# A 16-layer network on one core: 6 of 16 rows of a GpSimd multiply go to VectorE, and new turn tables

### Which function is being tuned?

```python
def _diff_attn(x, Wq, Wk, Wv, lq1, lq2, lk1, lk2, Wo, bo):      # H = 16 heads, D = 4
    b, n, d = x.shape
    scale = D ** (-0.5)
    q = (x @ Wq.T).reshape(b, n, H, D, 2).transpose(0, 1, 4, 2, 3).reshape(b, n, 2 * H, D) * scale
    k = (x @ Wk.T).reshape(b, n, H, D, 2).transpose(0, 1, 4, 2, 3).reshape(b, n, 2 * H, D)
    v = (x @ Wv.T).reshape(b, n, H, 2 * D).transpose(0, 2, 1, 3)
    att = jnp.nan_to_num(jnp.einsum('bnqd,bnkd->bnqk', q, k))
    att = jax.nn.softmax(att.astype(jnp.float32), axis=-1)
    lam = jnp.exp(jnp.sum(lq1 * lk1)) - jnp.exp(jnp.sum(lq2 * lk2)) + LAMBDA_INIT
    att6 = att.reshape(b, n, 2, H, 2, H)
    att2 = att6[:, :, 0, :, 0, :] - lam * att6[:, :, 1, :, 1, :]
    out = jnp.einsum('bnah,bhnd->bnad', att2, v)                # the change acts here
    out = _rmsnorm(out) * (1.0 - LAMBDA_INIT)
    return out.reshape(b, n, d) @ Wo.T + bo
```

### Which lines change?

VectorE multiplies rows 0 to 5 of the 16 rows of value products right behind the differences, in the same stage, and GpSimd rows 6 to 15, as before in its own stage. VectorE now also waits for its last subtraction before it goes on, since its own multiply reads the result. All four turn tables are replaced. Their lengths and their counts of ones stay those of the same stages; what changes is the order in which the two samples' stages are woven, throughout all 16 layers, and the number of slot 1's stages left over: from 3 to 1 on GpSimd, 5 to 2 on ScalarE, 6 to 2 on TensorE, 9 to 4 on VectorE.

The tables, cut to their first line each (the other lines are replaced in the same way):

```diff
 TURNS = {
-    "gpsimd": (3,
-        "0100110001001100010111101000110000101111111110100000000111111110011000100010000111111110100000000111"
+    "gpsimd": (1,
+        "0100110100001110100101110100000100011111111010000000011111111001100010000100011111111010000000011111"
...
-    "scalar": (5,
-        "1001110111010001000000001001011011101011101011011111001000011000010111001111110100001011110010110001"
+    "scalar": (2,
+        "1001110100100101000100000101110111110100100101111001000011000010111001111101001001011110010110001011"
...
-    "tensor": (6,
-        "0011111111000000000000010101010010001011101011101011011001101101111010110101000110001010111001001100"
+    "tensor": (2,
+        "0011110000011010001001000101110100101010101001011011010010101110101101010001100010101110010010101010"
...
-    "vector": (9,
-        "0000110011001010101111100100100110110100010011110011001000010001011110011001101111101110001101110011"
+    "vector": (4,
+        "0000110001111011010101100100100101101101100100110011001100000110110011110010010110011011010001111010"
...
```

The code:

```diff
@@ -511,7 +511,12 @@
                     dve.tensor_tensor(a3, e3[:, 0:16, 0:16], sm[:, 0:16].unsqueeze(2).to_broadcast([P, 16, 16]), ALU.mult)
                     dve_done(dve, dve.tensor_tensor(t3, e3[:, 16:32, 16:32],
                                                     sm[:, 16:32].unsqueeze(2).to_broadcast([P, 16, 16]), ALU.mult))
-                    dve.tensor_tensor(att, att, tmp, ALU.subtract).then_inc(*sig("att_ready", s).up())
+                    done(dve, "att_ready", dve.tensor_tensor(att, att, tmp, ALU.subtract), s)
+                    pv = prod.rearrange("p (a d h) -> p a d h", a=16, d=8)
+                    v = qkv[:, t * 384 + 256:t * 384 + 384].rearrange("p (h d) -> p d h", d=8)
+                    dve_done(dve, dve.tensor_tensor(pv[:, 0:MINE], att.rearrange("p (a h) -> p a h", h=16)[:, 0:MINE].unsqueeze(2)
+                                                    .to_broadcast([P, MINE, 8, 16]),
+                                                    v.unsqueeze(1).to_broadcast([P, MINE, 8, 16]), ALU.mult))
                 for s in (yield 22 + 18 * t):
                     qkv, prod, sc, ex, att, tmp, oa, mx, sm = L0a_buf(s)
                     dve.wait_ge(*sig("values_ready", s).next(dve))
@@ -539,6 +544,8 @@
                 dve_done(dve, dve.tensor_tensor(resid[s][:], resid[s][:], inner[s][:], ALU.add))
             yield from add_vector(dve, 55, resid, resid, b=2)
 
+        MINE = 6
+
         def L0a_gpsimd(pool):
             yield from two_rstds_gpsimd(pool, 1, 1e-5, 1e-5)
             for t in range(TT):
@@ -561,8 +568,9 @@
                     pool.wait_ge(*sig("products_used", s).next(pool))
                     pv = prod.rearrange("p (a d h) -> p a d h", a=16, d=8)
                     v = qkv[:, t * 384 + 256:t * 384 + 384].rearrange("p (h d) -> p d h", d=8)
-                    pool.tensor_tensor(pv, att.rearrange("p (a h) -> p a h", h=16).unsqueeze(2).to_broadcast([P, 16, 8, 16]),
-                                       v.unsqueeze(1).to_broadcast([P, 16, 8, 16]), ALU.mult)\
+                    pool.tensor_tensor(pv[:, MINE:16], att.rearrange("p (a h) -> p a h", h=16)[:, MINE:16].unsqueeze(2)
+                                       .to_broadcast([P, 16 - MINE, 8, 16]),
+                                       v.unsqueeze(1).to_broadcast([P, 16 - MINE, 8, 16]), ALU.mult)\
                         .then_inc(*sig("values_ready", s).up())
                 for s in (yield 22 + 18 * t):
                     pool.wait_ge(*sig("products_used", s).next(pool))
```

More of the change, by code:

```diff
@@ L79 @@
 TURNS = {
-    "gpsimd": (3,
-        "0100110001001100010111101000110000101111111110100000000111111110011000100010000111111110100000000111"
-        "11111000111010011010011001010011100010101010101010"),
-    "scalar": (5,
-        "1001110111010001000000001001011011101011101011011111001000011000010111001111110100001011110010110001"
[L85 to L89, removed]
@@ L99 @@
-    "vector": (9,
-        "0000110011001010101111100100100110110100010011110011001000010001011110011001101111101110001101110011"
[L101 to L106, removed]
+    "gpsimd": (1,
+        "0100110100001110100101110100000100011111111010000000011111111001100010000100011111111010000000011111"
+        "11100011101001101001100101001110010101100101100101"),
@@ new lines @@
+    "scalar": (2,
+        "1001110100100101000100000101110111110100100101111001000011000010111001111101001001011110010110001011"
+        "1100000000010111011110100101010111010100001100000101110111101010010101110101000101000000000111100001"
+        "1001111111000011110011010010010111011011101000000000100001001011111000101110110000000011111000001001"
+        "1010101011111110000001111101111011011101110010001010001100110011001101111010001110100000000111100001"
+        "0111111110000001111000011001111101111110010110100000100000001110000110111111100000111100110100100101"
+        "11011011110110100111000110010110100101"),
@@ new lines @@
+    "tensor": (2,
+        "0011110000011010001001000101110100101010101001011011010010101110101101010001100010101110010010101010"
+        "1001011011010010101110101101101101110000001001000101110100100110010010101101100110101101011101010001"
+        "1000010101110100100110010100101101100110101101011101100110010000011000000110110011101100110110110100"
+        "1010010110101010101001000100000000000000000010000100000100010010101101111111110101111111110111110111"
+        "0110011100110101010000100100101011010111010111100101101101010101000110100100110000001001001010010010"
+        "1001001101100100110110010011011011101111111101101111111101010000011000000101001101011101010111001010"
+        "1011110101110101110101001100100100000000011011001110110011011011010010100101101011111101010010101011"
+        "1001010100101011100100110101"),
@@ new lines @@
+    "vector": (4,
+        "0000110001111011010101100100100101101101100100110011001100000110110011110010010110011011010001111010"
+        "1100001010001111001001011001101101000111101000101011101010101001001001010001011011001111001000111000"
+        "1101110001111010110000100100111100100011100011011100011110100010100001011100100011000101001000110111"
+        "0000001111111111111111000000011010011100001010110001100010101000000100110001000000000011111111111110"
+        "1110011111111110000000111101101011010110100101000100110010001100100100000000000011111111111111110011"
+        "1111000001110101110001100011010001000100100100100011101100000011111111111111110000001101011100010100"
+        "001110111000110101110100010101110101000110110100"),
```

### What did one profiled run look like?

The page is one execution under the profiler, slowest core; times in us unless marked ns, Lnnn a source line. Parts: engine busy times, 40 slices in busy tenths (PEclk is TensorE's granted clock), DMA queues, the critical chain, the costliest instruction groups (busy, mean ns, idle before and its releaser), DMA issues.

```text
span 7883.6 us, 103861 instructions
## 1 busy us (share of the span) xinstructions
PE 5557.6 (70%) x41986; PEld 3753.5 (48%) x41986; DVE 4773.5 (61%) x9776; ACT 2741.8 (35%) x4508; POOL 1747.9 (22%) x1996
## 2 busy tenths in 40 slices
PE   1789647896478864788647886478864788647886
PEld 0456424564245642456424564245542465434654
DVE  5673576735776457764577645775457754577544
ACT  0334413344133431334323343133432334323443
POOL 3220142201422014310142101421014210142101
PEclk9889768998689986899768997689976899768987
DMA  2000000000000000000000000000000000000000
GB/s 81 1 1 1 2 2 1 1 1 2 2 1 1 1 2 2 1 1 1 1 2 1 1 1 1 2 1 1 1 3 1 1 1 1 3 1 1 1 1 2
DMA packets 20097, 26.55 MB, mean 3 GB/s; under 512 B 4256, under 2 KB 16416, under 8 KB 19360
## 3 DMA queue, kind: packets, MB, share of 16 engines
q1 hardware_dynamic: 19616, 19.90, 0.8%
HBM read 17.80 MB, written 2.10 MB: 3 GB/s over the span
## 4 chain that ended last, share of the span: by engine, by line
PE 51%; DVE 31%; ACT 8%; POOL 6%; issue 3%; SPq 0%; DMA 0%; DVEq 0%; POOLq 0%; ACTq 0%
PE psum L1502 6%; PE psum L1484 5%; PE psum L441 5%; PE psum L1108 4%; DVE maxima L927 3%; PE psum L1029 3%; POOL rstd L378 3%; PE psum L423 3%; PE psum L823 2%; PE psum L1072 2%; PE psum L1139 2%; DVE arena L1265 2%; ACT arena L718 2%; PE psum L1056 2%; DVE arena L490 2%
## 5 line engine op out<-in xcount | busy, mean ns | idle before, releaser
L377 POOL TENSOR_SCALAR rstd<-mv 128x2 f32<-128x2 f32 (+3 forms) x448 | 99.2, 221 | 5116.8 <-DVE mv L364 3296.7
L927 DVE TENSOR_REDUCE maxima<-psum 128x4 f32<-128x1024 f32 (+1 forms) x512 | 575.0, 1151 | 116.4 <-PE psum L798 113.5
L718 ACT ACTIVATE arena<-psum 128x1024 f32<-128x1024 f32 (+1 forms) x512 | 495.2, 971 | 349.1 <-PE psum L855 348.5
L1029 PE MATMUL psum<-L0f_wqkv,arena 128*128 128x512 f32 x768 | 484.8, 758 | 116.7 <-DVE arena L1238 92.5
L1265 DVE RECIPROCAL arena<-psum 128x256 f32<-128x256 f32 x256 | 449.4, 1755 | 158.4 <-PE psum L1108 156.5
L423 PE MATMUL psum<-ident,tok 128*128 128x128 f32 x416 | 108.0, 349 | 617.2 <-DVE tok L528 331.5
L1484 PE MATMUL psum<-arena,L1f_w 128*128 128x256 f32 x2048 | 531.2, 383 | 0.0
L1502 PE MATMUL psum<-arena,L1f_w 128*128 128x256 f32 x2048 | 526.5, 382 | 0.0
L1523 ACT ACTIVATE arena<-psum 128x512 f32<-128x512 f32 x512 | 304.6, 597 | 572.6 <-PE psum L1502 572.5
L378 POOL TENSOR_TENSOR rstd<-rstd,minus_half 128x2 f32<-128x2 f32 (+3 forms) x464 | 449.1, 968 | 38.8 <-POOL rstd L377 0.2
L1208 POOL TENSOR_TENSOR arena<-arena,minus_half 128x8 f32<-128x8 f32 x256 | 432.0, 1687 | 21.3
(11 more groups left out here) (379 smaller groups left out, 12990.8 us busy)
## 6 DMA issues: line engine op xcount, KB each, us to landing
L1f_w<-in_L1f_w SPq DMA_DIRECT2D x2, 2048.0 KB, 10.9
tok<-in_x SPq DMA_DIRECT2D x16, 128.0 KB, 2.2
out<-resid SPq DMA_DIRECT2D x16, 128.0 KB, 1.8
L0f_wqkv<-in_L0f_wqkv SPq DMA_DIRECT2D x2, 768.0 KB, 5.9
L3b_dec<-in_L3b_dec SPq DMA_DIRECT2D x1, 768.0 KB, 7.5
L0f_w<-in_L0f_w SPq DMA_DIRECT2D x2, 341.0 KB, 6.4
L0a_w<-in_L0a_w SPq DMA_DIRECT2D x2, 256.0 KB, 2.7
L0f_wo<-in_L0f_wo SPq DMA_DIRECT2D x2, 256.0 KB, 6.3
```

The source lines that it names most:

```text
L718: act.activation(p, src, ACT.Exp, scale=a.scale).then_inc(*sig("exp_done", s).up())
L927: dve.tensor_reduce(maxima[s][:, at:at + 4].rearrange("p (i h) -> p h i", h=2), psum[s][:, first * BANK:(first + 2) * BANK].rearrange("p ( ...
L1029: pe.matmul(bank(s, c), sh(s, t), w[f"L0f_wqkv{l}"][:, c * BANK:(c + 1) * BANK], start=True, stop=True)\
```

### How fast was the old version?

| | before |
|---|---|
| time, median of 3 runs | 7884.5 us |
| profiled execution: its time / its span | 7885.43 / 7883.6 us |
| TensorE (PE) busy | 5557.6 us, 70% |
| VectorE (DVE) busy | 4773.5 us, 61% |
| ScalarE (ACT) busy | 2741.8 us, 35% |
| GpSimd (POOL) busy | 1747.9 us, 22% |
| chain that ended last | PE 51%, DVE 31%, ACT 8%, POOL 6%, issue 3% |
| granted TensorE clock, mean | 0.831 |

### What was expected?

The prediction took VectorE to set the pace in the first layer's attention and mostly TensorE in the rest of a round. It forecast 7884.5 - 22 (split) - 15 (tables) = 7,847 us, range 7,795 to 7,895.

### Faster or slower?

The kernel now needs 1.1% less time.

The kernel after takes 7793.99 us (median of 4 runs, 7792.8 to 7795.09), the kernel before 7884.11 us; the ratio is 0.9886, 95% interval 0.9874 to 0.9898. That lies 1 us under the range of the prediction and is 2.4 times the gain that it forecast.

What follows compares the result with a forecast made beforehand.

Steps and rivals of the forecast that it cites:

- 22 us for the split: First layer's attention, 32 products: at most 35 us gained, taken as 22 because VectorE's added 0.92 us gives some back.
- 15 us for the tables: Whole rounds: new lags and interleaving suit the shorter product and close idle time; 15 us gained, uncertain by twice that.
- 0.92 us for VectorE's six rows: Value product: 768 outputs per partition, priced from the 1,024-wide multiply's 1.22 us, so about 0.92 us.
- 3.35 for GpSimd's ten: Value product: GpSimd's 10 of 16 rows take 3.35 of 5.36 us, excluding VectorE's part; the pair ends after 4.27 us.
- The bound of 35 us: First layer's attention: each of 32 products ends 1.1 us earlier, so at most 35 us gained.

### Why was the prediction wrong: the tables, put at 15 us of 37, were most of the gain?

**The main cause.** Most of the 90 us come from the new order in which the stages of the two samples of a round (slot 0 and slot 1) are woven, not from the product that VectorE and GpSimd now split. With the new tables alone the kernel took 7,811 us, 73 us less than before; with the split alone 7,849 us, 35 us less; with both 7,794. On top of the split the tables are worth 55 us, and exchanging them piece by piece divides that into some 35 us for the order around the round's end (twelfth sublayer to the third of the next round) and 19 for the many small changes in the middle. Identical instructions differed by 22 us between two kernels (last section), so the tables' 55 to 73 us are clear of that, and the middle's 19 are not.

**The step that failed.** The prediction summed 22 us for the split and 15 us for the tables, since it could find no row for the latter, and said that they "suit the shorter product". The first was about right in size (17 us by the medians on top of the new tables, 35 on top of the old), the second was 55 to 73. The tables didn't need the shorter product.

**What was on the rows and not read.** The numbers of left-over stages fell for all four engines in the diff, and slot 1 entered the first layer 45.7 us after slot 0; with the new tables the lag is 17 us. The shorter lag moves time between the slots more than it removes it. Slot 0's first local attention (the second sublayer, with VectorE and GpSimd work of its own) now begins while slot 1 has 17 us of its first layer left, not 47, and takes 161 us in the third round instead of 180 (with 111.4 us of VectorE's work in it instead of 127.8), but slot 1's takes 160.5 instead of 148.5, and the first layer, in which the slots are now together for longer, 117 instead of 112 for slot 0. At the round's end slot 0 takes 121 us for its last five sublayers instead of 118, and slot 1 125.5 instead of 143. A steady round gains 9 us by all changes together. With the split in both, the old order around the round's end (lag 45 us) against the new one (lag 17) makes 2.3 to 2.6 us of these, and 16 to 23 us in the last round, behind which nobody waits. Of the 91 us between the two profiled executions, 63 lie in the first seven rounds and 28 in the last, 979 us from slot 0's start to the end, for 1,007. That the shorter lag is what gains, and not another property of the same tables, is argued, not shown: no kernel had the new lag with otherwise old turns. With only the last end exchanged the stretch to the end changed by 5 and 11 us, so the last round's gain isn't made there alone.

**VectorE stalls behind GpSimd's product.** The prediction took it that VectorE's operations on SBUF operands last until GpSimd's product is through. That held for multiplications, scalings and clamps; reductions on SBUF operands kept their time. What VectorE instructions lost so beside a product was 122 us in a launch before, 107 with the new tables alone, 61 with the split alone and 56 with both. So the split cut this waiting, since GpSimd is through sooner behind VectorE's instruction; the new order, which sets a reduction behind the product in 16 of 32 cases, took 15 us of it alone and 5 on top of the split. The split's part isn't free: its 32 new multiplies cost VectorE 49 us, and VectorE's busy time fell by 11 us in all with the split alone. That the two engines take turns is what the Trainium skill says too (GPSIMD Engine Reference, Specifications table: contention with VectorE instructions that have two SBUF inputs or run in a two-port mode); the trace agrees: reductions kept their 2.28 us beside a product, while a clamp of 0.69 us took 3.76.

**The split's own price.** The prediction had 0.92 us for VectorE's six rows and 3.35 for GpSimd's ten, 1.1 us saved per product. Measured are 1.54 and 3.3, 4.78 by GpSimd's record for 5.36: 0.58 us saved, 19 us in 32 products. The 0.92 came from the score product's rate, 1.22 us for 1,024 outputs (1.19 ns each); the value product runs at 2.0 ns each. Its `v` operand is read in steps of 8 words, the score product's operands in runs of 4. The Trainium skill (Vector Engine (DVE) Microarchitecture Reference, Measured stream behaviour on trn2) gives 1.73 to 1.78 ns per column when a source hops at every element, 2.50 when both step by 24 words, and 1.05 when they come in adjacent pairs; the trace agrees in direction, with 2.0 and 1.19 ns. The new tables had no influence on either duration. No run changed the operand's layout, so the stride as the reason is argued, not shown. The bound of 35 us, which counted only the product's earlier end, was therefore nearly twice that end's 19 us. That the split alone measured 35 us doesn't bear the bound out: a part of it went with the clock. Up to the third sublayer, where the product acts, its rounds were 3.2 to 4.6 us shorter in five of seven and no shorter in two, and the fourth sublayer gained only in the rounds with a granted clock of 0.908 for 0.890. The 22 us taken for the split is thus near its worth by a sum whose terms were off: too much for the product's end, nothing for the shorter waits.

**What stays open.** The parts don't add up: 73 + 35 = 108 for 90. Both changes take from the same waiting of VectorE (15 and 61 us alone, 66 together), and the difference of 18 us is also as large as what goes with the granted clock. The kernel before had the fourth sublayer at 156.4 us in all its inner rounds (clock 0.890), the kernel after at 151.5 to 152.9 (0.908 to 0.933); but with the kernel after's own instructions and another last round it took 156 us in three of the first seven rounds. So up to 8 x 4.1 = 33 us of the 90 may be TensorE's clock in this sublayer, and whether the new order earns it or happened on it isn't settled. The kernel after's four runs stay within 2.3 us of each other, so repeating it doesn't show that chance. One more effect of the tables wasn't tested by itself: they spare ScalarE 32 table loads of 1.283 us, 16 by the order around the round's end and 16 by the middle's. On the chain that ended last such loads stand with 40 us before and 54 after, so no gain by them shows there, but none is ruled out.

### What carries over to other kernels?

When two samples are woven into fixed orders, change the order and the operation in separate kernels before crediting either, and look at the lag between the samples: here a lag of 17 us for 45, with the order that goes with it, was worth about 2.5 us in a steady round and 16 to 23 us in the last one, which no later round hides. A sublayer that gets shorter for one sample can have got longer for the other (19 us less, 12 us more), so count whole rounds. Where an engine's instructions are held up by another's, shortening the other's instruction cut the waits of all of them by half (122 to 61 us), reordering them by an eighth. Price a moved instruction by a row with the same operand strides, not by the same output count; and when a change touches a schedule as well as an operation, give the schedule a range as wide as the waits that it can move, not a token.

### What did the hardware show that was not expected?

Identical instructions in identical order take different times, and what differs with them in the traces is when TensorE's granted clock falls and rises. In the kernel after and in the one with only its last round changed, the fourth sublayer took slot 0 151.5 to 152.9 us or 156.0 to 156.1, and the fifth 58.0 or 61.7, in values that recur exactly; the rounds spread from 960 to 971 us in launches in which every round is the same. Seven identical rounds were 22 us (0.3%) apart between the profiled executions of two kernels, whose totals repeat within 2 and 8 us. The clock is at one of two levels, 1.2 or 2.4 GHz; the sublayer's mean was 0.908 to 0.933 of the full clock in the short case and 0.888 in the long. The mean over a launch doesn't tell it: of the kernel after's four runs the shortest, 7,792.8 us, had 0.837 and the others 0.843. Going by this one pair, an estimate: even with an interval of 0.15% around a ratio, a difference under some 20 us between two kernels here isn't yet the doing of their edits.

VectorE's multiply of 768 outputs took 1.54 us where another of 1,024 outputs takes 1.22 us, both float32 with two broadcast inputs.
